# The last cross-attention plan with separate query, key, value and output products, two heads at once, and another order of the context attention step

### What does this kernel compute?

```python
def _L0_xattn_ref(x, media, media_mask, ln_gamma, ln_beta, Wq, Wkv, Wout):
    # 8 heads of 64; x: normalised tokens
    xn = (x - mu) * jax.lax.rsqrt(var + LN_EPS) * ln_gamma + ln_beta
    q = xn @ Wq * scale
    k, v = jnp.split(media @ Wkv, 2, axis=-1)
    q, k, v = (to_heads(q), to_heads(k), to_heads(v))
    sim = jnp.einsum('bhid,bhjd->bhij', q, k)
    sim = jnp.where(media_mask[:, None, None, :], sim, neg_inf)
    attn = jax.nn.softmax(sim - max(sim), axis=-1)
    out = jnp.einsum('bhij,bhjd->bhid', attn, v)
    return out.transpose(0, 2, 1, 3).reshape(...) @ Wout

def _L1_xattn_ref(encoder_hc, decoder_hq, w_sim, b_sim, W_qv, b_qv):
    Sim = (encoder_hc @ w1)[:, :, None] + (decoder_hq @ w2)[:, None, :] \
        + jnp.einsum('bid,bjd->bij', encoder_hc * w3, decoder_hq) + b_sim[0]
    A = jax.nn.softmax(Sim, axis=2)
    hq_hat = jnp.einsum('bij,bjd->bid', A, decoder_hq)
    ...
```

### What does the change do?

The xb plan gets its own program, `cross_tail`, with one item a step and lags of one to three steps. It keeps the three weight tensors of the reference in SBUF and computes q, k and v of an item with 4, 4 and 1 products, the keys and queries of two heads lying in the upper and the lower 64 rows. Score products of a pair of heads read different halves of the array's rows and write different PSUM banks; value products write different halves of the output partitions. The mask enters the score banks as a bf16 product with the identity. Maximum, subtraction, exponential, sum and division each work on four heads (100x512) at a time, the division on POOL. In the context attention, PE does the output products (y) after the second turn and the front transposes (c) after the third, and ACT does its two front copies after the exponentials.

```diff
@@ -559,11 +559,11 @@ (cross_attention)
+        wq, wkv, wout = sb("wq", [D, 4, D]), sb("wkv", [D, 8, D]), sb("wout", [D, 4, D])
...
-        cross_rows(nc, st, ins, "xb", wfold, ofold, gamma, beta, nanf, flag, (LAST_PLAN, None))
+        cross_tail(nc, st, ins, "xb", wq, wkv, wout, gamma, beta, nanf, flag, LAST_PLAN)
...
+def cross_tail(nc, st, ins, tag, wq, wkv, wout, gamma, beta, nanf, flag, plan):
...
+    H, HD, NP, KC = 8, 64, 4, D
...
+        probs = [[sb(f"probs{i}{g}", [S, NP, KC]) for g in range(2)] for i in range(2)]
+        probsT = [sb(f"probsT{g}", [KC, NP, S]) for g in range(2)]
+        outT = sb("outT", [D, NP, S])
+        top, total, inv = [[sb(f"{n}{i}", [S, 2, NP]) for i in range(2)] for n in ("top", "total", "inv")]
+        s_bank = [ps(f"s_bank{g}") for g in range(2)]
+        q_bank, k_bank, v_bank, pT_bank, o_bank, m_bank = [ps(n) for n in (
+            "q_bank", "k_bank", "v_bank", "pT_bank", "o_bank", "m_bank")]
+        Y = 256
...
+        def tensor_program(pe):
+            def turn_probs(u, g):
+                n = u.index()
+                at_least(pe, normed, 2 * n + g + 1)
+                at_least(pe, pT_read, 2 * n + g)
+                for i in range(NP):
+                    ins_ = pe.transpose(pT_bank[:, i * S:(i + 1) * S], probs[u.phase(2)][g][:, i, :], st.ident[0:S, 0:S])
+                ins_.then_inc(pT_ready, 1)
+
+            def step(t):
+                f, c, u, y = t.back(-2), t.back(-1), t.back(1), t.back(2)
+                if t.exists(N):
+                    n, two = t.index(), t.phase(2)
+                    at_least(pe, q_read, n + 1)
+                    at_least(pe, k_read, n + 1)
+                    at_least(pe, mask_made, n + 1)
+                    at_least(pe, shifted, 2 * n)
+                    for g in range(2):
+                        pe.matmul(heads(s_bank[g]), st.ident_b[0:S, 0:S],
+                                  mask_add[two][:, :].rearrange("p (a k) -> p a k", a=1).broadcast_to([S, NP, KC]),
+                                  start=True, stop=False)
+                    for i in range(NP):
+                        for g in range(2):
+                            ins_ = pe.matmul(s_bank[g][0:S, i * KC:(i + 1) * KC], qT[two][half(g), i, :],
+                                             kT[two][half(g), i, :], start=False, stop=(i == NP - 1))
+                            if i == NP - 1:
+                                ins_.then_inc(s_ready[g], 1)
+                if f.exists(N):
+                    n = f.index()
+                    at_least(pe, ln_done, n + 1)
+                    at_least(pe, front_read, 2 * n)
+                    at_least(pe, added, n - 4)
+                    at_least(pe, rows_loaded[f.phase(UN)], (f.index(PER) + 1) * 32)
+                    pe.transpose(m_bank[:, 0:S], xn[:, :], st.ident[0:S, 0:S])
+                    pe.transpose(m_bank[:, D:D + KC], rows_in[f.phase(UN)][:, :], st.ident[:, :]).then_inc(front_ready, 1)
+                if c.exists(N):
+                    n, two = c.index(), c.phase(2)
+                    at_least(pe, front_read, 2 * (n + 1))
+                    at_least(pe, q_read, n)
+                    for i in range(NP):
+                        ins_ = pe.matmul(q_bank[:, i * S:(i + 1) * S], wq[:, i, :], xnT[two][:, :], start=True, stop=True)
+                    ins_.then_inc(q_ready, 1)
+                if u.exists(N):
+                    turn_probs(u, 0)
+                if c.exists(N):
+                    n, two = c.index(), c.phase(2)
+                    at_least(pe, k_read, n)
+                    for i in range(NP):
+                        ins_ = pe.matmul(k_bank[:, i * KC:(i + 1) * KC], wkv[:, i, :], ctxT[two][:, :], start=True, stop=True)
+                    ins_.then_inc(k_ready, 1)
+                if u.exists(N):
+                    turn_probs(u, 1)
+                if c.exists(N):
+                    n, two = c.index(), c.phase(2)
+                    at_least(pe, v_read, n)
+                    pe.matmul(v_bank[:, :], ctxT[two][:, :], wkv[:, NP:2 * NP, :].rearrange("p j n -> p (j n)"),
+                              start=True, stop=True).then_inc(v_ready, 1)
+                if y.exists(N):
+                    n = y.index()
+                    at_least(pe, o_read, n + 1)
+                    if t.back(-2).exists(N):
+                        at_least(pe, front_read, 2 * (n + 5))
+                    at_least(pe, added, n)
+                    for i in range(NP):
+                        ins_ = pe.matmul(m_bank[0:S, Y:Y + D], outT[:, i, :], wout[:, i, :], start=(i == 0), stop=(i == NP - 1))
+                    ins_.then_inc(y_ready, 1)
+                if u.exists(N):
+                    n = u.index()
+                    at_least(pe, pT_read, 2 * (n + 1))
+                    at_least(pe, v_read, n + 1)
+                    at_least(pe, o_read, n)
+                    for i in range(NP):
+                        for g in range(2):
+                            ins_ = pe.matmul(o_bank[half(g), i * S:(i + 1) * S], v[u.phase(UN)][:, i, g, :],
+                                             probsT[g][:, i, :], start=True, stop=True)
+                            if i == NP - 1:
+                                ins_.then_inc(pv_done[g], 1)
+
+            run_steps(pe, step, 2, N, 2, PER, 1)
+
+        def scalar_program(act):
+            def keep_probs(u, g):
...
+                act.activation(probsT[g][:, :, :], pT_bank[:, 0:NP * S].rearrange("p (h q) -> p h q", h=NP), ACT.Copy)\
+                    .then_inc(pT_read, 1)
...
+            def exponential(t, g):
...
+                p = probs[t.phase(2)][g][:, :, :]
+                act.activation(p, p, ACT.Exp, scale=SCALE).then_inc(exp_done, 1)
...
+            def step(t):
+                f, c, u = t.back(-2), t.back(-1), t.back(1)
+                if f.exists(N):
...
+                    act.activation(xnT[two][:, :], m_bank[:, 0:S], ACT.Identity, bias=beta[:, 0:1], scale=gamma[:, 0:1])\
+                        .then_inc(front_read, 1)
+                    act.activation(ctxT[two][:, :], m_bank[:, D:D + KC], ACT.Copy).then_inc(front_read, 1)
+                if c.exists(N):
...
+                    act.activation(qT[c.phase(2)][:, :, :], q_bank[:, 0:NP * S].rearrange("p (h q) -> p h q", h=NP), ACT.Copy)\
+                        .then_inc(q_read, 1)
+                if u.exists(N):
+                    keep_probs(u, 0)
+                if t.exists(N):
+                    exponential(t, 0)
+                if c.exists(N):
...
+                    act.activation(kT[c.phase(2)][:, :, :], k_bank[:, :].rearrange("p (h k) -> p h k", h=NP), ACT.Copy)\
+                        .then_inc(k_read, 1)
+                if u.exists(N):
+                    keep_probs(u, 1)
+                if t.exists(N):
+                    exponential(t, 1)
+                if c.exists(N):
...
+                    act.activation(v[c.phase(UN)][:, :, :, :].rearrange("p i g d -> p (i g d)"), v_bank[:, :], ACT.Copy)\
+                        .then_inc(v_read, 1)
...
+            run_steps(act, step, 2, N, 2, PER, 1)
...
+        def vector_program(dve):
+            def step(t):
+                y = t.back(2)
+                if y.exists(N):
...
+                    dve.tensor_copy(outT[:, :, :], o_bank[:, 0:NP * S].rearrange("p (h q) -> p h q", h=NP)).then_inc(o_read, 1)
+                y = t.back(3)
+                if y.exists(N):
...
+                    p = plan.start + n
+                    x = st.xs[:, p, :]
...
+                    dve.scalar_tensor_tensor(x, m_bank[0:S, Y:Y + D], nanf[:, bass.ds(p, 1)], x, ALU.mult, ALU.add)\
+                        .then_inc(added, 1)
+                if t.exists(N):
...
+                    for g in range(2):
...
+                        dve.tensor_reduce(top[two][:, g, :], heads(s_bank[g]), AX.X, ALU.max).then_inc(max_done, 1)
...
+                    for g in range(2):
+                        dve.wait_ge(max_done, 2 * n + g + 1)
+                        dve.tensor_tensor(probs[two][g][:, :, :], heads(s_bank[g]), over_keys(top[two][:, g, :]), ALU.subtract)\
+                            .then_inc(shifted, 1)
+                if y.exists(N):
...
+                    p = plan.start + n
+                    dve.wait_ge(added, n + 1)
+                    dve.bn_stats(st.stats[:, p, :], st.xs[:, p, :])
+                c = t.back(-3)
+                if c.exists(N):
...
+                    p = plan.start + n
...
+                    dve.tensor_scalar(xn[:, :], st.xs[:, p, :], st.mean[:, bass.ds(p, 1)], st.rstd[:, bass.ds(p, 1)],
+                                      ALU.subtract, ALU.mult).then_inc(ln_done, 1)
+                if t.exists(N):
...
+                    for g in range(2):
...
+                        dve.tensor_reduce(total[two][:, g, :], probs[two][g][:, :, :], AX.X, ALU.add).then_inc(summed, 1)
...
+                    dve.wait_ge(summed, 2 * (n + 1))
```

(83 more changed lines are left out.)

109 lines of the change are left out of this document (added).

### What did one profiled run look like?

How to read it: one execution, slowest core, us unless ns; L and a number is a source line. 1 busy time by engine, 2 the same in 40 slices (tenths; PEclk the granted TensorE clock), 3 DMA queues, 4 the chain that set the end, 5 groups by cost and what they waited for, 6 DMA issues and landing times. The chain is left out here.

```text
span 1553.4 us, 40286 instructions
## 1 busy us (share of the span) xinstructions
PE 1258.3 (81%) x13210; PEld 953.2 (61%) x13211; DVE 930.5 (60%) x2975; ACT 646.3 (42%) x1882; POOL 440.7 (28%) x687
## 2 busy tenths in 40 slices
PE   0799995899899899995393799999589999997253
PEld 0466663688689788874393455555357777775112
DVE  3677774556466555557235355555446776766876
ACT  0223231566466476652261233333144554540064
POOL 1555550000000055544451322222022323310032
PEclk9999998799989899995697699999889999996555
DMA  2000000100000000006222000000122222210001
GB/s 65 1 2 0 0 0 29 32 13 8 6 21 10 10 8 10 8 4 160 60 70 64 3 2 0 0 0 0 51 77 97 77 94 95 76 59 0 14 0 43
DMA packets 46398, 49.34 MB, mean 32 GB/s; under 512 B 16314, under 2 KB 38494, under 8 KB 46278
## 3 DMA queue, kind: packets, MB, share of 16 engines
q1 hardware_dynamic: 40796, 41.65, 9.1%
q0 software_dynamic: 3456, 5.20, 1.2%
q10 hardware_dynamic: 2026, 1.02, 0.2%
HBM read 41.46 MB, written 6.38 MB: 31 GB/s over the span
## 5 line engine op out<-in xcount | busy, mean ns | idle before, releaser
L502 POOL TENSOR_TENSOR a_split<-a_qk,all_headmask 128x400 f32<-128x400 f32 x128 | 106.5, 852 | 190.5 <-ACT a_qk L350 188.0
L357 ACT ACTIVATE a_probsT<-a_psum 100x800 f32<-100x800 f32 x64 | 53.6, 838 | 217.8 <-PE a_psum L292 217.8
L1446 PE MATMUL cp_h_bank<-cp_probsT,cp_rows 128*128 128x100 f32 x768 | 108.3, 285 | 7.3 <-ACT cp_probsT L1506 7.3
L1446 PEld LDWEIGHTS cp_h_bank<-cp_probsT,cp_rows 128*128 128x128 f32 x768 | 94.6, 194 | 30.6 <-issue 16.8
L1506 ACT ACTIVATE cp_probsT<-cp_pT_bank 128x400 f32<-128x400 f32 x96 | 48.3, 503 | 127.4 <-PE cp_pT_bank L1435 126.7
L920 POOL TENSOR_SCALAR xb_probs<-xb_probs,xb_inv 100x128 f32<-100x128 f32 x128 | 77.0, 602 | 65.5 <-DVE xb_inv L858 65.4
L1621 DVE TENSOR_REDUCE cp_top<-cp_sbank 100x1 f32<-100x722 f32 x64 | 55.2, 904 | 66.0 <-PE cp_sbank L1462 66.0
L1462 PE MATMUL cp_sbank<-cp_kT,cp_qrep 32*100 32x361 f32 x1024 | 90.8, 493 | 0.6 <-ACT cp_qrep L1530 0.6
L433 DVE RECIPROCAL a_rsum<-a_psum 128x100 f32<-128x100 f32 x64 | 50.1, 782 | 58.6 <-PE a_psum L326 58.6
L469 DVE TENSOR_TENSOR a_lowered<-a_psum,all_lower 128x400 f32<-128x400 f32 x64 | 36.7, 574 | 73.4 <-PE a_psum L300 73.4
L442 DVE TENSOR_REDUCE a_top<-a_psum 100x8 f32<-100x800 f32 x64 | 63.2, 987 | 24.4 <-PE a_psum L262 24.4
(11 more groups left out here) (439 smaller groups left out, 3523.4 us busy)
## 6 DMA issues: line engine op xcount, KB each, us to landing
cp_rows<-in_ctx SPq DMA_DIRECT2D x32, 704.0 KB
ex_xin<-routed SPq DMA_DIRECT2D x32, 64.5 KB, 1.8
ex_w<-in_L_ffn_W SPq DMA_DIRECT2D x2, 1024.0 KB
cp_rows<-in_ctx SPq DMA_DIRECT2D x128, 4.5 KB
ex_back<-answers SPq DMA_DIRECT2D x4, 400.0 KB
xa_rows<-in_ctx SPq DMA_DIRECT2D x8, 192.0 KB
xm_rows<-in_ctx SPq DMA_DIRECT2D x8, 128.0 KB
xb_rows<-in_ctx SPq DMA_DIRECT2D x16, 64.0 KB
```

What stands on the lines that cost most here:

```text
L502: ins = pool.tensor_tensor(split[slot][:, w, :, :], q[:, w:w + 1, :].broadcast_to([D, HG, S]), st.headmask[:, :].rearrange("p (g a) -> p g ...
L1446: i = pe.matmul(h_bank[:, 0:S], rows_in[u.phase(UN)][:, c, :], probsT[two][:, j, :], start=(c == 0), stop=(c == NC - 1))
```

### How fast was the old version?

| | before |
|---|---|
| time, median of 2 runs | 1557.49 us (1553.82 to 1561.17) |
| the profiled execution's own time | 1554.91 us |
| its span | 1553.4 us |
| PE busy | 1258.3 us (81%), 13210 records |
| DVE busy | 930.5 us (60%) |
| ACT busy | 646.3 us (42%) |
| POOL busy | 440.7 us (28%) |
| the xb output copies (L874), first to last start | 551.0 to 695.6 us |
| the cp score products (L1462), first to last start | 1127.5 to 1393.7 us |

### Did it help?

New time over old: 0.9758, so faster.

The kernel takes 1518.94 us (1516.81 to 1521.07, 2 runs) against 1557.49 us. The ratio is 0.9758, 95% interval 0.9723 to 0.9792: 38.6 us or 2.4% less. The profiled execution has a span of 1515.3 us against 1553.4.

A forecast was written before the change was run, and what follows sets the result against it. TensorE was taken to bound the last cross-attention part: 7.7 us an item, 1.9 less, gives 30 us over sixteen items, less 4 for fill and drain, plus 2 from the context attention: minus 28 us, 1529 us, range 1506 to 1553.

The forecast's parts named there:

- PE sets the pace: Last cross-attention part: TensorE bounds it, 38.09 of 40 us busy at full clock, with zero wait before score products.
- 129 ns a record: Last cross-attention part: 309 PE records in 40 us give about 129 ns each, used to price the new program's records.
- The 9.6 us for an item before: Old last cross-attention part: GpSimd divides 100 head rows in 120 us, hence 9.6 us per eight-head item, or 74 records.
- the 30 us: Last cross-attention part: sixteen items, each 1.9 us shorter, give back 30 us before fill and drain.
- A pair costs one record: Score and value products: eight pairs each on different array rows or columns overlap, 16 x 129 ns = 2.1 us an item.
- Other engines have room: New last part: VectorE 5.7 us and GpSimd 2.2 us an item, both under TensorE's 7.7 us.
- Fill and drain, and the context attention: Longer fill and drain of the last part costs 4 us; the context attention's new order gives 0 to 5, counted 2.
- the two likely ones: Whole kernel's outcome: faster by over 2%, chance 0.43, or within 2%, chance 0.51.

### Why was the prediction right, and where its sizes were off?

**Main cause.** Where all of an item's pieces run, the last plan's pace fell from 9.69 to 7.04 us an item, 2.65 us less, sixteen times 42.4 us. A longer fill and drain, with lighter items at both ends, took 5.2 us back, and the measured stretch is 37.2 us shorter. With the new last plan alone, the context attention in its old order, the kernel took 1516.34 us against 1556.67: all the gain is there. Two things made it.
- PE no longer waits for single heads, 1.7 us an item by the distances between starts (9.69 less 7.97 of work). Shown for half of it: with PE's transposes and value products reading constants, so that PE waited neither for the divided probabilities nor for their transposed copy, the old plan took 8.82 us an item, 0.87 less. With deeper buffers for the probabilities and their transposes, and true data, it took 9.23, 0.46 less; with those for the probabilities alone the wait moved to the transposes' copy and the kernel took 1556.70 us, as before. The other 0.85 us are argued from traces: in the one with constants the loads of the score products still idle 5.7 of 120 us, 2.0 of it until DVE frees a score bank and 2.8 with no release seen, and those of the query products 3.4 us until ACT has copied, 0.7 us an item together. After the change the softmax works on four heads at a time, an item behind, and no engine but PE ends an idle time of PE's in the middle of the plan.
- PE has less to do, 7.04 us an item instead of 7.97. Shown: with the even heads all ahead of the odd ones, the same products take 0.91 us an item more and the kernel 1530.82 us, 14.5 more than the 1516.34 of the new last plan alone. What else changed on PE cancels by the distances: half as many output records (1.75 to 0.96 us) and query records (1.78 to 0.87), and eight heads' scores, transposes and values that even apart need 3.49 us instead of 4.24 (mostly the values, 1.76 to 1.23, with 64 columns of weights instead of 128), against new key and value projections (0.92 + 0.89) and the mask (0.56).

How much of the waits went by working on four heads at a time and how much by the lag of an item is not shown: no run has one without the other.

**PE sets the pace.** The prediction took this from PE's busy share of 38 in 40 us and from the zero idle time in front of the score products. Half true for the kernel before. A record's modelled length of 250 to 280 ns is more than twice the distance to the next one, so it covers gaps, and 1.7 of 9.69 us, 18%, were waits inside a "busy" PE. Most of them stood in the same view at other lines: the weight loads of the transposes idled 12.2 of 120 us until POOL had divided. For the kernel after it holds: an item grew by what PE's pieces grew by, 0.91 us.

**129 ns a record.** This is the term that was mis-sized. It divided all of the time, waits too, by the records, and then charged it in a program without the waits: 7.7 us an item, where 7.04 was measured. PE's own 7.97 us for 74 records are 108 ns. Free of waits, a query record took 109 ns, a key record 115, a transpose 86. The mask was put at 0.45 us and took 0.56, the value projection at 0.85 and took 0.89; both are said to be scaled from a record of 361 columns and 493 ns, which by width would give 0.70 us for each 512-wide record, so neither term follows from it. The 9.6 us for an item before were read rightly. So the forecast gain of 1.9 us an item was 2.65, and the 30 us were 42.4.

**A pair costs one record.** Close by luck: 16 x 129 ns = 2.1 us were forecast and 1.89 measured, 131 ns for a score pair and 105 for a value pair, but two errors met. The same 32 records apart took 2.80 us, 88 ns each and not 129, and a pair saves a third and not a half. The row it was taken from, 1024 records of 493 ns in 90.8 us, could not tell the size, as records that use all rows overlap in such a view too (198 records of 275 ns in 38.2 us). The Trainium skill, "TensorEngine Tiling (Array Packing)", section "Theoretical Speedup", gives "Up to 2×" for a dimension of 64 or less; this trace has 1.57/1.05 = 1.5 for row halves and 1.23/0.84 = 1.46 for column halves.

**Other engines have room.** Right: DVE was forecast at 5.7 us an item and had 15 of 20 us, 5.2 of 7.04. The two divisions were forecast at 2.2 and took 2.08 us. From the end of an item's scores at about 603.0 to its last divided probabilities at 610.2 the trace has 7.2 us, forecast 7.

**Fill and drain, and the context attention.** Forecast 4 us back for fill and drain, measured 5.2. For the new order 2 us were counted; alone it gave a ratio of 0.9986 (0.9966 to 1.0005) and, from first score to last value product, 277.5 us against 277.7 in the old order at the same clock. PE is busy for 98% there.

**The range.** The whole gain was forecast at 28 us and was 38.6. The time lies inside the range given, and on the side that had the smaller chance of the two likely ones, faster by over 2%. PE's pace, the pairs and the room on the other engines were foreseen; the waits, by the distances the larger part of the gain, were not.

### What carries over to other kernels?

A busy share of a pipelined engine isn't its load: take the distance between starts in steps where nothing waits, compare it with the same steps that follow a wait, and look at the idle time of the weight loads. Compare full items with full items: a mean over a whole plan takes in lighter ones at its ends. A chain of small dependent steps, one per head, leaves gaps that deeper buffers only partly filled; with four heads at a time and a lag of an item they were gone. Where a product uses only half the rows or columns, alternate the halves; here that alone was worth a third of those products' time.

### What did the runs show of the hardware?

- f32 products on alternating halves of the array take two thirds of the time that they take with the halves one after the other, for row halves (1.05 against 1.57 us) and column halves (0.84 against 1.23 us) alike.
- A weight load of an f32 product took 192 ns with 128 columns, 163 ns for 64 rows and 100 columns, 167 ns for 128 rows and 100 columns and 136 ns with 64 columns. With 64 columns a value record apart costs 77 ns (1.23/16), with 128 columns of weights a query record 109 to 111. The Trainium skill, "TensorE: Matmul & The Clock Gate", section "LDWEIGHTS (loading the stationary operand)", says that the time goes by columns and not by rows. The traces agree for the products. For transposes they are mixed: loads of 128 columns took 140 ns with 100 rows and 167 ns with 128 in the kernel before, 139 and 142 ns in the kernel after.
- In the last products of the context attention the granted clock fell to the lower level in three of eight executions, and not in two others with the same order of instructions. The 8 us with the fall have a mean of 0.57 and 36 PE records, those without 1.00 and 50 to 54. The fall made the context attention about 3 us longer. PE had been about as busy just before, 1.43 to 1.48 of 2 us where it fell and 1.41 in one where it didn't.
